# A first routing group of two tiles, choice by max instructions, and slots initialised in three parts

### What does this kernel compute?

```python
xn = layernorm(x)
# branch 1: gated linear recurrences in both directions over sequences
xg = gelu(xn)
for W in (fwd, bwd):
    p = xg @ Wx + bx
    a = sigmoid(p @ Wga + bga) * sigmoid(a_logit)
    h = scan(h * a + sqrt(1 - a * a) * sigmoid(p @ Wgx + bgx) * p) @ Wo + bo
y1 = gelu((h_fwd + h_bwd) / 2 + xn) @ ld_W + ld_b + xn
# branch 2: 16 experts, two per token, at most 320 rows for each expert
logits = xn @ gate_w.T;  probs = sigmoid(logits)
top_vals, sel = top_k(probs, 2)
slot = sel * 320 + rank of the choice among its expert's choices (dropped from 320 on)
padded[slot] = xn                                  # 16 x 320 x 128
out = gelu(padded @ w1) @ w2                       # 128 -> 256 -> 128, per expert
y2 = sum over the two choices of out[slot] * weight
return x + y1 + y2
```

### Which lines change?

The first group has two tiles instead of four: groups of 2, 2, 4 and 8 tiles, and loads of x, normalisation, transposes and logits in five parts of 2, 2, 4, 4 and 4 tiles. The choice uses VectorE's `max` (the eight largest, in order) and `max_index` (their positions), one of each per tile, in place of a reduction, a comparison, a product, a reduction and a comparison for each choice. Both copies of a row are written at once by the normalisation, and GpSimd's and ScalarE's copies go. All tiles but the first two are normalised by ScalarE. The slots are initialised in three DMAs, by the rank in an expert (0 to 127, 128 to 255, 256 to 319), in packets of half the size; the scatters of tiles 0, 1 and 2 wait for one part each. One spare indirect DMA to a buffer of its own goes ahead of the scatters. The programs of DVE, ACT and PE are put in a new order.

```diff
-    GROUPS = [(0, 4), (4, 12), (12, 16)]
+    GROUPS = [(0, 2), (2, 4), (4, 8), (8, 16)]
+
+    LOADS = [(0, 2), (2, 4), (4, 8), (8, 12), (12, 16)]
+
+    INIT = [(0, P), (P, 2 * P)]
...
+    INIT.append((2 * P, CAP))
...
-    ER = 4
+    ER = 2
...
+    spare_rows = nc.dram_tensor("spare_rows", [P, ROW], fp32, kind="Internal").ap()
...
+            def load_x(i):
+                start, end = LOADS[i]
+                sp.dma_start(x[:, start:end, :], x_ap[:, start:end, :]).then_inc(s_x[i], 16)
+
+            def empty_slots(i):
+                lo, hi = INIT[i]
+                n = (hi - lo) // ER
+                sp.dma_start(slot_rows.rearrange("(e c) r -> e (c r)", e=E)[:, lo * ROW:hi * ROW].rearrange(
+                                 "e (p f) -> p e f", p=n),
+                             empty_rows[0:n].rearrange("p n r -> p (n r)").unsqueeze(1).to_broadcast(
+                                 [n, E, ER * ROW])).then_inc(s_slots_empty[i], 16)
+
+            load_x(0)
             sp.dma_start(wgate[:], w_gate).then_inc(s_wgate, 16)
-
+            load_x(2)
+            load_x(4)
             sp.wait_ge(s_empty, 2)
-            sp.dma_start(slot_rows.rearrange("(p a n) r -> p a (n r)", p=P, n=ER),
-                         empty_rows[:].rearrange("p n r -> p (n r)").unsqueeze(1).to_broadcast(
-                             [P, NSLOT // P // ER, ER * ROW])).then_inc(s_slots_empty, 16)
+            empty_slots(0)
             sp.dma_start(watt[:], w_att.rearrange("d (n f) -> d n f", f=P)).then_inc(s_wts, 16)
             sp.dma_start(cols[:], cols_in).then_inc(s_wts, 16)
+            empty_slots(1)
+            empty_slots(2)
             sp.dma_start(ldb[:], ldb_in.partition_broadcast(P)).then_inc(s_wts, 16)
             sp.wait_ge(s_dcst, 2)
+            sp.wait_ge(s_slots_empty[2], 16)
             sp.dma_start(choice_rows.rearrange("(p a n) d -> p a (n d)", p=P, n=8),
                          zeros[:].unsqueeze(1).to_broadcast([P, T * K // P // 8, 8 * P])).then_inc(s_zeroed, 16)
...
             then_wait(nc.gpsimd.memset(ident[:], 0.0))
             nc.gpsimd.affine_select(out=ident[:], in_=ident[:], compare_op=ALU.not_equal, fill=1.0, base=0,
                                     pattern=[[-1, P]], channel_multiplier=1).then_inc(s_cst, 1)
+            nc.gpsimd.memset(ones[:], 1.0).then_inc(s_cst, 1)
+            nc.gpsimd.memset(empty_rows[:, :, 0:ID], 0.0).then_inc(s_empty, 1)
+            nc.gpsimd.memset(empty_rows[:, :, ID:ROW].bitcast(i32), NO_ID).then_inc(s_empty, 1)
             then_wait(nc.gpsimd.memset(before[:], 0.0))
 
...
-            nc.gpsimd.iota(first_key[:], pattern=[[-1, E]], base=E, channel_multiplier=0,
+            nc.gpsimd.iota(expert_id[:], pattern=[[1, E]], base=0, channel_multiplier=0,
...
+            for k in range(K):
+                nc.gpsimd.iota(rows[:, :, k, ID:ROW].bitcast(i32), pattern=[[P * K, NT], [0, 1]], base=k,
+                               channel_multiplier=K).then_inc(s_id, 1)
+
+            then_wait(nc.gpsimd.iota(lane[:], pattern=[[0, 1]], base=0, channel_multiplier=1))
+            pool.wait_ge(s_empty, 2)
+            pool.indirect_dma_start(spare_rows, bass.IndirectOffsetOnAxis(lane[:, 0:1], 0),
+                                    empty_rows[:, 0, :], None, bounds_check=P - 1,
+                                    oob_is_err=False).then_inc(s_spare, 16)
...
-            def copy_rows(c):
-
-                pool.wait_ge(s_xn[c], TC)
-                nc.gpsimd.tensor_copy(rows[:, c * TC:(c + 1) * TC, 1, 0:P],
-                                      rows[:, c * TC:(c + 1) * TC, 0, 0:P]).then_inc(s_rows2, 1)
-
-            for c in (0, 2, 1):
-                copy_rows(c)
 
             pool.wait_ge(s_id, K)
-            pool.wait_ge(s_slots_empty, 16)
             for g, (start, end) in enumerate(GROUPS):
                 pool.wait_ge(s_slot, g + 1)
-                pool.wait_ge(s_rows2, end // TC)
                 for j in range(start, end):
+                    if j < len(INIT):
+                        pool.wait_ge(s_slots_empty[j], 16)
                     for k in range(K):
                         pool.indirect_dma_start(slot_rows, bass.IndirectOffsetOnAxis(slot[:, k, j:j + 1], 0),
                                                 rows[:, j, k, :], None, bounds_check=NSLOT - 1,
                                                 oob_is_err=False).then_inc(s_sent, 16)
+            pool.wait_ge(s_spare, 16)
 
...
-            act.dma_start(x[:, TC:2 * TC, :], x_ap[:, TC:2 * TC, :]).then_inc(s_x[1], 16)
+            for i in (1, 3):
+                start, end = LOADS[i]
+                act.dma_start(x[:, start:end, :], x_ap[:, start:end, :]).then_inc(s_x[i], 16)
...
-            def root(c):
-                act.wait_ge(s_var, c + 1)
-                nc.scalar.activation(std[:, c * TC:(c + 1) * TC], mv[:, c * TC:(c + 1) * TC, 1], ACT.Sqrt,
-                                     bias=consts[:, 0:1]).then_inc(s_std, 1)
-
-            def copy_out(c):
-                act.wait_ge(s_xnt_ps[c], 1)
-                nc.scalar.copy(xn_t[:, chunk(c)], bank(GATE[c])).then_inc(s_xnt, 1)
+            def root(i):
+                act.wait_ge(s_var, i + 1)
+                js = slice(*LOADS[i])
+                nc.scalar.activation(std[:, js], mv[:, js, 1], ACT.Sqrt, bias=consts[:, 0:1]).then_inc(s_std, 1)
+
+            def copy_out(i):
+                start, end = LOADS[i]
+                act.wait_ge(s_xnt_ps, i + 1)
+                nc.scalar.copy(xn_t[:, start * P:end * P], xnt_bank(i)).then_inc(s_xnt, 1)
 
             def gelu_in(c):
-                act.wait_ge(s_xnt, c + 1)
+                act.wait_ge(s_xnt, c + 2)
                 nc.scalar.activation(xg_t[:, chunk(c)], xn_t[:, chunk(c)], ACT.Gelu_apprx_tanh).then_inc(s_xg, 1)
...
-            def normalise(c):
-
-                act.wait_ge(s_shift, c - 1)
-                act.wait_ge(s_x[c], 16)
-                for j in range(c * TC, (c + 1) * TC):
-                    nc.scalar.activation(rows[:, j, 0, 0:P], x[:, j, :], ACT.Identity, scale=rstd[:, j:j + 1],
-                                         bias=shift[:, j:j + 1]).then_inc(s_xn[c], 1)
+            def normalise(i):
+
+                act.wait_ge(s_shift, i)
+                act.wait_ge(s_x[i], 16)
+                for j in range(*LOADS[i]):
+                    nc.scalar.activation(rows[:, j, :, 0:P], x[:, j, :].unsqueeze(1).to_broadcast([P, K, P]),
+                                         ACT.Identity, scale=rstd[:, j:j + 1],
+                                         bias=shift[:, j:j + 1]).then_inc(s_xn[i], 1)
 
             act.wait_ge(s_dcst, 1)
             load_table(ACT.Sqrt)
             root(0)
             root(1)
             copy_out(0)
+            normalise(1)
             root(2)
+            copy_out(1)
+            normalise(2)
+            copy_out(2)
             root(3)
-            normalise(2)
+            root(4)
             normalise(3)
-            copy_out(1)
-            copy_out(2)
-            copy_out(3)
             load_table(ACT.Gelu_apprx_tanh)
             gelu_in(0)
+            copy_out(3)
+            normalise(4)
             gelu_in(1)
             gelu_in(2)
+            copy_out(4)
             gelu_in(3)
             act.wait_ge(s_wts, 48)
             project(0)
             load_table(ACT.Sigmoid)
             project(1)
-
-            act.wait_ge(s_rows2, NC - 1)
-            act.wait_ge(s_xn[NC - 1], TC)
-            nc.scalar.copy(rows[:, (NC - 1) * TC:, 1, 0:P], rows[:, (NC - 1) * TC:, 0, 0:P]).then_inc(s_rows2, 1)
...
-            def moments(c):
-                dve.wait_ge(s_x[c], 16)
-                for j in range(c * TC, (c + 1) * TC):
+            def statistics(i):
+                dve.wait_ge(s_x[i], 16)
+                for j in range(*LOADS[i]):
                     last = nc.vector.bn_stats(stats[:, j, :], x[:, j, :])
-                then_wait(last)
-                for j in range(c * TC, (c + 1) * TC):
+                last.then_inc(s_stats, 1)
+
+            def variances(i):
+                dve.wait_ge(s_stats, i + 1)
+                for j in range(*LOADS[i]):
                     last = nc.vector.bn_aggr(mv[:, j, :], stats[:, j, :])
                 last.then_inc(s_var, 1)
 
-            def deviations(c):
-                dve.wait_ge(s_std, c + 1)
-                nc.vector.reciprocal(rstd[:, c * TC:(c + 1) * TC], std[:, c * TC:(c + 1) * TC]).then_inc(s_rstd, 1)
+            def deviations(i):
+                js = slice(*LOADS[i])
+                dve.wait_ge(s_std, i + 1)
+                nc.vector.reciprocal(rstd[:, js], std[:, js]).then_inc(s_rstd, 1)
+                dve.wait_ge(s_rstd, i + 1)
+                if i:
+                    nc.vector.scalar_tensor_tensor(shift[:, js], mv[:, js, 0], -1.0, rstd[:, js],
+                                                   ALU.mult, ALU.mult).then_inc(s_shift, 1)
 
             def normalise(j):
```

(198 more changed lines are left out.)

3 lines of the change are left out of this document (removed).

### Where does the old version spend its time?

How to read it: one execution, slowest core, us unless ns; L and a number is a source line. 1 busy time by engine, 2 the same in 40 slices (tenths; PEclk the granted TensorE clock), 3 DMA queues, 4 the chain that set the end, 5 groups by cost and what they waited for, 6 DMA issues and landing times.

```text
span 141.1 us, 1801 instructions
## 1 busy us (share of the span) xinstructions
PE 98.7 (70%) x501; PEld 64.0 (45%) x501; DVE 82.7 (59%) x228; ACT 57.7 (41%) x98; POOL 79.5 (56%) x96
## 2 busy tenths in 40 slices
PE   0969999979989566666999999899989930000000
PEld 0247674424324111115988989678687930000000
DVE  3698765894999599937535426062332295006970
ACT  4039699866667855624330330312303000005700
POOL 6111157778777877700067777778777887600720
PEclk9999999999999999999999999999999996555555
DMA  4999981821111111145538366584631101049641
GB/s 107 326 387 280 390 360 57 252 72 59 56 37 56 56 56 46 47 114 124 169 93 249 121 216 212 169 234 156 173 100 46 54 28 49 32 125 348 234 151 35
DMA packets 17911, 20.73 MB, mean 147 GB/s; under 512 B 2254, under 2 KB 14288, under 8 KB 17904
## 3 DMA queue, kind: packets, MB, share of 16 engines
q1 hardware_dynamic: 11104, 11.98, 27.2%
q10 hardware_dynamic: 4496, 4.46, 9.8%
q0 software_dynamic: 2304, 4.21, 9.0%
HBM read 10.65 MB, written 10.52 MB: 150 GB/s over the span
## 4 chain that ended last, share of the span: by engine, by line
POOL 25%; issue 22%; PE 19%; DMA 15%; DVE 13%; POOLq 1%; DVEq 0%; ACT 0%; SPq 0%
POOL slot_rows L329 15%; POOL choice_rows L344 10%; PE ps L903 8%; PE ps L891 6%; DMA choice_rows<-ye,tags 5%; DVE acc L743 4%; DMA back<-choice_rows 3%; DMA x<-x_d 3%; DMA xe<-slot_rows 2%; DMA slot_rows<-rows,slot 2%; PE ps L881 2%; PE ps L767 2%; PE ps L777 1%; DVE stats L541 1%; DVE rows L553 1%
## 5 line engine op out<-in xcount | busy, mean ns | idle before, releaser
L344 POOL DMA_INDIRECT choice_rows<-ye,tags x40 | 39.9, 997 | 23.3 <-DVE ye L699 13.0
L329 POOL DMA_INDIRECT slot_rows<-rows,slot x32 | 31.4, 982 | 12.7 <-issue 12.7
L489 ACT ACTIVATE hid<-ps 128x640 f32<-128x640 f32 x16 | 11.3, 704 | 32.7 <-PE ps L891 32.3
L903 PE MATMUL ps<-w,hid 128*128 128x128 f32 x192 | 22.7, 275 | 0.0
L903 PEld LDWEIGHTS ps<-w,hid 128*128 128x128 f32 x192 | 22.1, 192 | 0.2 <-issue 0.2
L891 PE MATMUL ps<-xe_t,w 128*128 128x320 f32 x64 | 18.9, 438 | 1.5 <-DVE xe_t L711 0.9
L796 PE MATMUL ps<-proj,watt 128*128 128x512 f32 x32 | 14.7, 602 | 1.2 <-DVE gate_x L640 1.1
L891 PEld LDWEIGHTS ps<-xe_t,w 128*128 128x128 f32 x64 | 11.5, 190 | 6.0 <-issue 1.5
L703 DVE COPY tags<-xe 128x5 int32<-128x5 int32 x8 | 1.5, 184 | 20.4 <-SPq L261 20.4
L515 ACT ACTIVATE back<-back,weight 128x128 f32<-128x128 f32 x14 | 4.4, 390 | 20.1 <-DMA back<-choice_rows 20.1
L743 DVE SCALAR_TENSOR_TENSOR acc<-back,weight,acc 128x128 f32<-128x128 f32 x16 | 7.0, 500 | 9.6 <-DMA back<-choice_rows 9.6
(11 more groups left out here) (94 smaller groups left out, 149.0 us busy)
## 6 DMA issues: line engine op xcount, KB each, us to landing
w<-w_d ACTq DMA_DIRECT2D x16, 256.0 KB, 3.4
slot_rows<-empty_rows SPq DMA_DIRECT2D x1, 2580.0 KB, 12.8
xe<-slot_rows SPq DMA_DIRECT2D x7, 322.5 KB, 3.8
choice_rows<-zeros SPq DMA_DIRECT2D x1, 2048.0 KB, 14.3
x<-x_d SPq DMA_DIRECT2D x3, 256.0 KB, 4.9
back<-choice_rows SPq DMA_DIRECT2D x3, 256.0 KB, 6.2
back<-choice_rows SPq DMA_DIRECT2D x2, 384.0 KB, 5.7
choice_rows<-ye,tags POOLq DMA_INDIRECT x40
```

The costliest lines, as they stand in the source:

```text
L329: pool.indirect_dma_start(slot_rows, bass.IndirectOffsetOnAxis(slot[:, k, j:j + 1], 0), rows[:, j, k, :], None, bounds_check=NSLOT - 1, oo ...
L344: pool.indirect_dma_start(choice_rows, bass.IndirectOffsetOnAxis(tags[:, r, n:n + 1], 0), ye[:, r, n, :], None, bounds_check=last_id, oob_ ...
L489: nc.scalar.activation(hid[:, o, :, o * HALF:o * HALF + CAP], ps[:, HID[o]:HID[o] + FB, 0:CAP], ACT.Gelu).then_inc(s_gelu, 1)
L903: last = mm(ps[:, RES[o], n * P:(n + 1) * P], hid[:, o, b, n * P:(n + 1) * P], w2[:, r, o, b, :], start=(b == 0), stop=(b == FB - 1))
```

### How long did it take before?

| | |
|---|---|
| median of the runs | 143.61 us |
| the profiled execution's own time | 142.94 us |
| its span in the profile | 141.1 us |
| PE, DVE, ACT, POOL busy | 98.7, 82.7, 57.7, 79.5 us |
| chain that ended last, by engine | POOL 25%, issue 22%, PE 19%, DMA 15%, DVE 13% |
| L329, scatter to the slots | 15.3% of the chain |
| L344, scatter of the results | 9.6% of the chain |

### Faster or slower?

Slower: a run takes 6.7% more time than it did.

The changed kernel takes 153.78 us (median of four runs, 152.73 to 154.28) beside 143.94 us before, with a fourth run of it in the median: ratio 1.0673, 95% interval 1.0605 to 1.0741. It is slower by 9.8 us. The profiled execution took 152.73 us, 9.8 us more than that of before, and its span is 9.7 us longer.

A forecast was written before the change was run, and what follows sets the result against it. The prediction took the later first branch, meeting the scatters at TensorE's transposes, to set the time: 143.6 + 6.5 - 1.1 = 149.0 us, range 145.0 to 152.0.

The forecast's parts named there:

- the order of the instructions: Routing of the later tiles: each engine keeps its order, so the remaining parts run one after the other.
- earlier scatters alone: Where scatters and first branch meet, at TensorE's transposes of the first slots: earlier scatters give at most 1.1 us.
- The slots of the first two tiles: First group's slots: expected near 12.9 us, a lead of 4.8 us.
- those of the second group, its place: Second group's slots: estimated at 18.8 us, after a whole round of normalisation, transposes, copy, logits and ranks.
- ScalarE's third normalisation: On ScalarE: starts from 20.9 us, where the same line began at 11.1 us before.
- The third group's place: Third group's slots: near 28 us, wanted by the scatters at 24.
- One reading of the diff: The second part's statistics were said to wait behind the first group's slots; no size given.
- about 29 to 31 us: First projection, behind ScalarE's list and a wait for TensorE: about 29 to 31 us instead of 20.9.
- The decays: In the first branch, at 29.55 us before: shift by 5 to 8 us, less than the projection.
- The slack of 1.1 us: First branch before the transposes of the first slots: past 1.1 us of slack, the rest shifts with it.
- lose their lead in the third group: GpSimd's scatters lose their lead at the third group, whose slots come near 28 us, wanted at 24.
- The way to a faster kernel: Rounds overlap, projections start as before, decays start 3 us earlier, scatters keep their lead: 140.5 us; faster by over 1%: 0.15.

### Why was the prediction right in direction and mechanism, and wrong in size?

The forecast was 149.0 us, 145 to 152, slower by over 1% with a chance of 0.77. Measured were 153.78 us against 143.94: the direction holds, the loss is nearly twice the forecast's 5.4 us, and the time lies above the range.

**The main cause is the order of the instructions, as forecast.** Each engine works through its own list, and the change put the later tiles' statistics, roots and normalisation behind the slots of the group before, which need a round over ScalarE, TensorE and VectorE. So the first two tiles have slots 5.4 us earlier (12.3 instead of 17.7 us), but in the first branch, the one with the scan, the first projection's result starts 12.9 us later (33.76 instead of 20.88), its decays 9.8 us later, and this branch ends last. With nothing changed but the order on VectorE and ScalarE, these preparations put ahead of the waits, the kernel took 146.56 us, a ratio of 1.0207 instead of 1.0673: 4.7 of 6.7 points come back, though TensorE's matmuls in this stretch stayed slow.

**What was right, step by step.** The forecast said that earlier scatters alone can give at most 1.1 us, because the first branch ends 1.14 us before the first slots land. How exactly the two meet was seen with the shorter choice alone put into the kernel before: the branch's last matmuls came 1.06 us earlier, the wait for the slots grew to 2.39 us, and the time was 144.64 us, no gain. The slots of the first two tiles were put at 12.9 us and came at 12.3; those of the second group, its place, at 18.8, and it ended at 19.15; ScalarE's third normalisation (tiles 8 to 11) from 20.9, and it began at 20.90. The third group's place was put near 28 us, wanted at 24: it ended at 29.3, and GpSimd idled 4.31 us for it. One reading of the diff was off and cost nothing: not the statistics of tiles 4 to 7 stand behind the first group's slots, but a later step of them, the reciprocals of the deviations.

**The step that failed is the term "about 29 to 31 us" for the first projection's result: the wait for TensorE in it was made too small.** The result came at 33.76 us. The forecast went through ScalarE's list from 20.9 us on: eight normalisations at 0.40 us or a little more, a table load of 1.28 us, four GELUs and two copies, with a wait for TensorE of no stated size among them. The copies and the GELUs in the kernel before:

```profile
15.38 1.56 ACT L384 COPY xn_t<-ps 128x512 f32<-128x512 f32 x3 [1.07 <-PE ps L767]
...
18.36 2.17 ACT L388 ACTIVATE xg_t<-xn_t 128x512 f32<-128x512 f32 x4
```

So the list makes 20.9 + 3.2 + 1.28 + 2.17 + 1.04 = 28.6 us, and "29 to 31" left 0.4 to 2.4 us for the wait. It measured 4.11 us, and the eight normalisations, which store two copies of a row, took 0.52 us each, 0.9 us more in all. In the wait ScalarE stands for the last part's transposes, and these stand behind the logits of tiles 8 to 11 and the first projections in TensorE's list. The forecast gave these matmuls no time, and they ran slow: TensorE had waited at 9 us, its granted clock had fallen to 0.50, the 1.2 GHz level, and it stayed there until 32 to 34 us. The first projections took 3.76 us where the second took 1.95, and the eight logits 1.86 where later ones took 1.06. By these durations, 3.76 - 1.95 + 1.86 - 1.06, the low clock is an estimated 2.6 us of the term, and without it the result would stand at about 31.1 us.

What the low clock is worth in the time is less certain. With 20 filling matmuls in TensorE's gaps the kernel took 151.8 us, a ratio of 1.0512, some 2.3 us less. But in the one execution of it with a trace, the longest at 153.12 us, the low clock only lay elsewhere, from 28 to 38 us: the first projection's result came 2.2 us earlier, the decays 0.3 us earlier and the transposes of the first slots 0.8 us later. So the price of the slow matmuls on top of the order is argued, not shown.

**From there to the end.** The decays were put 5 to 8 us late and were 9.8 late, and the first branch's last matmuls came 10.3 us late (71.74 instead of 61.40 us). The slack of 1.1 us was used up as forecast: the transposes of the first slots, at 63.66 us before, come at 72.71, 9.05 us later and with no wait. In the expert stage another 0.65 us is added up to the span's difference of 9.7 us; the page of the profile shows TensorE waiting there 2.0 us for transposed rows where it waited 0.9, and this was not tested.

**The slots' own path was late too, more than forecast.** The forecast let the scatters only lose their lead in the third group. The scatters lost it and more: GpSimd also waited 2.21 and 0.98 us for the second and third part of the initialisation and 5.08 us for the last eight tiles' slots, and the read of the slots was issued at 66.60 us instead of 60.97. So even with the first branch on time the slots alone would have come some 5.6 us late, by these two times an estimate.

**The way to a faster kernel that the forecast named** (rounds that overlap, the scatters keeping their lead, 140.5 us) asks for just what the order does not allow. Even with the better order the branch ended later than before: the transposes came at 66.55 us, not 63.66, and with filling matmuls as well the ratio was 1.0064 (1.0014 to 1.0113), the median 145.81 us. An earlier first scatter showed as time in no run: putting the initialisation back into one DMA moved it from 13.2 to 17.5 us, and the kernel took 152.52 us, within the intervals the same as with three parts (ratio 1.0592 beside 1.0673).

What stays open is the rest of 2% with the better order. Its decays start 2.66 us later than before (32.21 to 29.55), of which the slack takes 1.14; the other 1.4 us of the 2.89 us by which the transposes are late arise behind the decays. Part may be the clock, part the last tiles' transposes, copy and logits, which still stand between the first projections and the gates.

### What carries over to other kernels?

When a stage is cut into smaller groups so that the first one leaves sooner, write the instruction lists of all engines beside each other and follow the second and third group: whatever stands behind a wait of the group before is done serially, and what needs no result of that group goes ahead of the wait. Before shortening one of two branches that meet, read from the rows how long the meeting point waits for each; here it was 1.14 us, and no lead beyond it could have counted. Follow a lead to the last instruction of its own path too: here the first scatter came 5.6 us earlier and the last one 5.65 us later. A sum over matmuls behind new waits needs a second column at the lower clock.

### What did the runs show of the hardware?

The record of the granted clock and the durations can disagree. In the run that put the initialisation back into one DMA, TensorE's stretches (stretch, length, PE busy, granted clock, DMA share, GB/s) are recorded at 1.00:

```profile
9.50:14.00 4.50, 1.68 (x8) 1.00 1.00 282
...
26.00:32.00 6.00, 5.99 (x22) 1.00 0.07 22
```

Yet eight logits take 1.86 us there and the first projections 3.76, to the hundredth what they take in the changed kernel, where 0.50 is recorded. The trace of the kernel before has the same: its first eight logits take 1.86 us at 9.69 us, recorded at 1.00, and later ones 0.96. The Trainium skill, page "TensorE: Matmul & The Clock Gate", section "Seeing it yourself", says that these trace events have been seen to be unreliable; this trace agrees, so the durations of equal matmuls decide. Transfers are no reason for the slow projections, as the DMA share there is 0.07.

The initialisation in three parts, with packets of half the size, is done later as a whole: the DMA that waits for the third part is issued at 20.16 us, while the single DMA of before, issued at 2.6 us, landed 12.8 us later, at 15.4. What of this is the packets was not separated: the second and third part are issued only at 6.2 and 8.4 us, and the changed kernel with one DMA had it landed 13.9 us after its issue.

`max_index` shows in the trace as two instructions, MATCH_VALUE_LOAD (0.07 to 0.09 us) and FIND_INDEX8 (0.17 us), a pair about every 0.15 us; `max` costs 0.09 us a tile. The choice for eight tiles takes 3.1 us (34.35 to 37.46) where the reductions and comparisons took 4.2 (18.71 to 22.89). That the positions take a pass of their own is also what the Trainium skill says, page "Vector Engine (DVE) Microarchitecture Reference", section 3.9.
